# A graph network with the adjacency matrix built in batches of 1024 edges instead of 2048

### What does this kernel compute?

```python
src = randint(0, 6250, (100000,))
dst = (6250 * uniform((100000,)) ** 2).astype(int32)    # many edges end at the low nodes
order = argsort(dst); src, dst = src[order], dst[order]
...
x = layernorm(x + L0(x, edge_weight))   # 3 GCN convolutions: segment_sum(h[src] * norm, dst)
x = layernorm(x + L1(x))                # 2 SAGE convolutions: mean over the neighbours
x = layernorm(x + L2(x))                # 5 gated steps: segment_sum((h @ w)[src], dst), then a GRU
x = layernorm(x + L3(x))                # 1 convolution
```

### What was edited?

Eight rows of 128 edges make a batch, not sixteen: 98 batches, not 49, and as many adds as before. In each batch VectorE compares the first three rows (six of sixteen before) and ScalarE the other five (ten before). As a row is compared only with the rows behind it, a batch has 36 blocks of 128 by 128 to compare, not 136. The broadcast copies of the keys have four slots of 1024 keys, not two of 2048. The rest of the diff adapts the order of the batches and what depended on their odd number.

```diff
--- before.py
+++ after.py
@@ -31,7 +31,7 @@
 EPS = 1e-5
 ARENA = 49088
 
-TB = 16
+TB = 8
 B = P * TB
 NB = -(-E // B)
 TILES = NB * TB
@@ -50,11 +50,12 @@
 AHEAD = 16
 LAST_TILES = -(-(E - (NB - 1) * B) // P)
 HALF_UP = (CHUNKS + 1) // 2
-ORDER = [NB - 1] + [t - d for t in range(NB - 2, 8, -4) for d in (1, 3, 0, 2)] + [7, 5, 2, 4, 1, 6, 3, 0]
+ORDER = [NB - 1] + [t - d for t in range(NB - 2, 8, -4) for d in (1, 3, 0, 2)] + [7, 5, 8, 2, 4, 1, 6, 3, 0]
 PAD_EDGES = EDGES - E
 PAD_AT = B - PAD_EDGES
 KEY_BIT = 0x50000000
-DVE_ROWS = 6
+DVE_ROWS = 3
+KEY_SLOTS = 4
 
 BANK = 512
 UC = 4
@@ -197,8 +198,6 @@
     psZ, psN, psR = psum[0:NB, 4, 0:P], psum[0:NB, 5, 0:P], psum[0:SPLIT, 6, 0:NB]
     psF, psL = psum[0:1, 7, 0:NB], psum[0:1, 7, P:P + NB]
     Eq = take(P, [2, EQ_SLOT], BF16)
-    end = at[0]
-    at[0] -= EQ_SLOT // 2
     ends = take(P, [2, TILES], I32)
     w, rest = take(P, [TILES], F32), take(P, [TILES], F32)
     cell, tmp = (take(P, [TILES], I32) for _ in range(2))
@@ -207,9 +206,9 @@
     dst_f = take(P, [TILES], F32)
     far, near_ = take(P, [NB], F32), take(P, [NB], F32)
     limits, order = take(NB, [SPLIT], F32), take(NB, [1], F32)
-    at[0] = end
     farthest, nearest, needed, last_of = take(NB, [1], F32), take(NB, [1], F32), take(NB, [SPLIT], F32), take(SPLIT, [1], F32)
-    reach, meets, meets2, landed_by = (take(1, [2, NB], F32) if i == 0 else take(1, [NB - 1], F32) for i in range(4))
+    reach, meets, meets2, landed_by = (take(1, [2, NB], F32) if i == 0 else take(1, [2 * (NB // 2)], F32) for i in range(4))
+    meets, meets2 = meets[:, 0:NB - 1], meets2[:, 0:NB - 1]
     key, flip = (take(P, [TILES], I32) for _ in range(2))
     spare0 = take(P, [2 * TB], I32)
     dlo, dhi = take(P, [TILES], BF16), take(P, [TILES], BF16)
@@ -218,7 +217,7 @@
     power, above, place = take(P, [1], F32), take(P, [1], F32), take(P, [2], I32)
     ramp = take(P, [P], F32)
     pcol = take(P, [1], F32)
-    krow = take(P, [2, B], F32)
+    krow = take(P, [KEY_SLOTS, B], F32)
     ohl, ohv = take(P, [TB, P], F32), take(P, [2, TB, 2, CHUNKS], F32)
     total, more, later = take(P, [3, TB], F32), take(P, [TB], F32), take(P, [TB], F32)
     apart = take(P, [2, (TB - DVE_ROWS) * P], BF16)
@@ -226,7 +225,7 @@
     names = "rows_in edges_in key_used ramps ident_set zero_set key_set keys_out far_set far_turned zones_set row_used " \
             "equal_set own_set apart_set late_rows batch_counted cell_set dve_step merged hot_set dump_zeroed x_pad_set needed_set needed_turned spare_set"
     s = {n: sems(n) for n in names.split()}
-    row_in = [sems(f"row_in{i}") for i in range(2)]
+    row_in = [sems(f"row_in{i}") for i in range(KEY_SLOTS)]
     w_zeroed = [sems(f"w_zeroed{i}") for i in range(2)]
     c_zeroed = [sems(f"c_zeroed{i}") for i in range(2)]
     loaded = persist["loaded"]
@@ -287,11 +286,11 @@
         rows = keys.rearrange("(b e) -> b e", e=B)
 
         def load_keys(b):
-            act.dma_start(krow[:, b % 2, :].bitcast(I32),
-                          rows[b:b + 1, :].to_broadcast([P, B])).then_inc(row_in[b % 2], 16)
-
-        load_keys(0)
-        load_keys(1)
+            act.dma_start(krow[:, b % KEY_SLOTS, :].bitcast(I32),
+                          rows[b:b + 1, :].to_broadcast([P, B])).then_inc(row_in[b % KEY_SLOTS], 16)
+
+        for b in range(KEY_SLOTS):
+            load_keys(b)
         keyf = key.bitcast(F32)
         act.wait_ge(s["key_used"], 1)
         late = TB - DVE_ROWS
@@ -302,7 +301,7 @@
             n = b * late + u
             if n >= 2:
                 act.wait_ge(s["late_rows"], n - 1)
-            act.activation(apart[:, u % 2, 0:(TB - j) * P], krow[:, slot, j * P:], ACT.Square,
+            act.activation(apart[:, n % 2, 0:(TB - j) * P], krow[:, b % KEY_SLOTS, j * P:], ACT.Square,
                            bias=keyf[:, b * TB + j:b * TB + j + 1], scale=-1.0).then_inc(s["apart_set"], 1)
 
         def equality(b, u):
@@ -310,12 +309,12 @@
             j, slot = DVE_ROWS + u, b % 2
             at = row_start(j)
             act.wait_ge(s["apart_set"], b * late + u + 1)
-            act.activation(Eq[:, slot, at:at + (TB - j) * P], apart[:, u % 2, 0:(TB - j) * P], ACT.Relu,
+            act.activation(Eq[:, slot, at:at + (TB - j) * P], apart[:, (b * late + u) % 2, 0:(TB - j) * P], ACT.Relu,
                            bias=one[:, 0:1], scale=-1.0,
                            accum_out=total[:, b % 3, j:j + 1]).then_inc(s["late_rows"], 1)
 
         for b in range(NB):
-            act.wait_ge(row_in[b % 2], 16 * (b // 2 + 1))
+            act.wait_ge(row_in[b % KEY_SLOTS], 16 * (b // KEY_SLOTS + 1))
             if b >= 2:
                 act.wait_ge(s["batch_counted"], b - 1)
             if b >= 3:
@@ -325,10 +324,10 @@
                 if u + 1 < late:
                     distance(b, u + 1)
                 equality(b, u)
-            if b + 2 < NB:
+            if b + KEY_SLOTS < NB:
                 act.wait_ge(s["row_used"], b + 1)
                 act.wait_ge(s["late_rows"], (b + 1) * late)
-                load_keys(b + 2)
+                load_keys(b + KEY_SLOTS)
 
     def gpsimd(pool):
         for to, step in ((ramp, 0), (pcol, 1)):
@@ -429,7 +428,8 @@
                           cell[:, 0:2 * pairs * TB].rearrange("p (b j) -> p b j", j=2 * TB),
                           spare0.unsqueeze(1).to_broadcast([P, pairs, 2 * TB]), ALU.bitwise_xor)
         dve.tensor_copy(persist["dump_idx"], spare0[:, 0:2]).then_inc(s["spare_set"], 1)
-        dve.tensor_tensor(flip[:, 2 * pairs * TB:], cell[:, 2 * pairs * TB:], spare0[:, 0:TB], ALU.bitwise_xor)
+        if NB % 2:
+            dve.tensor_tensor(flip[:, 2 * pairs * TB:], cell[:, 2 * pairs * TB:], spare0[:, 0:TB], ALU.bitwise_xor)
 
         link(dve.tensor_copy(V[:, :, 0], w))
         link(dve.tensor_tensor(rest, w, V[:, :, 0], ALU.subtract))
@@ -457,7 +457,7 @@
             link(dve.tensor_tensor(meets2, reach[:, 1, :NB - 1], reach[:, 0, 1:], ALU.is_le))
             link(dve.tensor_tensor(meets, meets, meets2, ALU.mult))
             link(dve.tensor_scalar(meets, meets, float(PER_BATCH), None, ALU.mult))
-            link(dve.tensor_tensor(meets, meets, landed_by, ALU.add))
+            link(dve.tensor_tensor(meets, meets, landed_by[:, 0:NB - 1], ALU.add))
             dve.tensor_copy(flight, meets).then_inc(flight_set, 1)
 
             link(dve.tensor_reduce(last_of, psR, AX, ALU.max))
@@ -471,12 +471,12 @@
 
         def compare_rows(b, slot):
 
-            dve.wait_ge(row_in[slot], 16 * (b // 2 + 1))
+            dve.wait_ge(row_in[b % KEY_SLOTS], 16 * (b // KEY_SLOTS + 1))
             if b >= 2:
                 dve.wait_ge(s["batch_counted"], b - 1)
             for j in range(DVE_ROWS):
                 at = row_start(j)
-                ins = dve.tensor_scalar(Eq[:, slot, at:at + (TB - j) * P], krow[:, slot, j * P:],
+                ins = dve.tensor_scalar(Eq[:, slot, at:at + (TB - j) * P], krow[:, b % KEY_SLOTS, j * P:],
                                         keyf[:, b * TB + j:b * TB + j + 1], None, ALU.is_equal, ALU.add,
                                         accum_out=total[:, b % 3, j:j + 1])
             ins.then_inc(s["row_used"], 1)
@@ -564,9 +564,11 @@
         batch(0, 0)
         batch(1, 1)
         batch(2, 0)
-        with pe.Fori(1, NB // 2) as i:
+        with pe.Fori(1, (NB - 1) // 2) as i:
             for u in range(2):
                 batch(2 * i + 1 + u, 1 - u)
+        if NB % 2 == 0:
+            batch(NB - 1, 1)
 
     return Programs(sync, scalar, gpsimd, vector, tensor)
```

### Where does the old version spend its time?

The page is one execution under the profiler, slowest core; times in us unless marked ns, Lnnn a source line. Parts: engine busy times, 40 slices in busy tenths (PEclk is TensorE's granted clock), DMA queues, the critical chain, the costliest instruction groups (busy, mean ns, idle before and its releaser), DMA issues.

```text
span 5212.9 us, 74403 instructions
## 1 busy us (share of the span) xinstructions
PE 4741.0 (91%) x25659; PEld 2551.9 (49%) x25659; DVE 1575.9 (30%) x2987; ACT 1364.7 (26%) x2522; POOL 2487.3 (48%) x1708
## 2 busy tenths in 40 slices
PE   4555555899999999999999999999999999999999
PEld 3555555444444444444555445444444444444444
DVE  9999999100000000100241003113021030220742
ACT  7999999100000111111110003112021020110410
POOL 4888888888888888888888800000000000000100
PEclk7655565999999999999999999999999999999999
DMA  9999998899999999999899985775867858668477
GB/s 345 345 338 336 330 342 234 234 326 293 298 265 296 294 285 308 267 299 287 249 266 264 296 285 178 256 255 176 299 206 231 277 165 294 215 216 286 139 239 249
DMA packets 792330, 1402.63 MB, mean 269 GB/s; under 512 B 268308, under 2 KB 513000, under 8 KB 760808
## 3 DMA queue, kind: packets, MB, share of 16 engines
q1 hardware_dynamic: 552012, 1342.89, 77.9%
q0 software_dynamic: 225792, 0.70, 8.0%
q10 hardware_dynamic: 14364, 56.99, 2.9%
HBM read 1160.09 MB, written 240.26 MB: 269 GB/s over the span
## 4 chain that ended last, share of the span: by engine, by line
PE 79%; ACT 15%; DMA 2%; DVE 2%; issue 1%; ACTq 0%; DVEq 0%; SPq 0%
PE psum L1069 67%; ACT arena L313 7%; ACT arena L305 7%; DMA arena<-W_adj 2%; PE psum L1017 2%; PE psum L1019 2%; PE psum L1024 1%; PE psum L1021 1%; PE psum L1126 1%; PE psum L1001 1%; DVE arena L479 1%; PE psum L559 0%; PE psum L1049 0%; PE psum L553 0%; PE psum L997 0%
## 5 line engine op out<-in xcount | busy, mean ns | idle before, releaser
L1069 PE MATMUL psum<-arena 128*128 128x512 f16 (+3 forms) x14014 | 3666.3, 422 | 16.4 <-ACT arena L1472 8.9
L1069 PEld LDWEIGHTS psum<-arena 128*128 (+2 forms) x14014 | 1669.6, 123 | 1955.6 <-issue 869.5
L605 POOL DMA_INDIRECT W_adj<-arena x784 | 1215.3, 1550 | 281.4 <-issue 241.2
L605 POOL DMA_INDIRECT C_adj<-arena x784 | 1217.5, 1553 | 242.1 <-issue 242.1
L876 POOL TENSOR_TENSOR arena<-arena 128x512 f32 (+1 forms) x13 | 21.7, 1672 | 1692.5 <-DVE arena L1672 1692.5
L479 DVE TENSOR_SCALAR_CACHE_REDUCE arena<-arena 128x2048 bf16<-128x2048 f32 (+5 forms) x294 | 571.9, 2006 | 0.0
L553 PE MATMUL psum<-arena 128*128 (+1 forms) x6664 | 211.2, 166 | 380.6 <-ACT arena L313 301.6
L305 ACT ACTIVATE arena<-arena 128x1280 bf16<-128x1280 f32 (+4 forms) x490 | 426.7, 880 | 40.8 <-ACT arena L313 27.6
L313 ACT ACTIVATE arena<-arena 128x1280 bf16<-128x1280 bf16 (+4 forms) x490 | 424.2, 866 | 0.0
L553 PEld LDWEIGHTS psum<-arena 128*128 128x128 bf16 x6664 | 207.0, 104 | 388.3 <-issue 349.4
L1948 DVE COPY arena<-psum 128x512 f32<-128x512 f32 (+1 forms) x39 | 23.2, 652 | 1006.9 <-PE psum L1126 1006.9
(11 more groups left out here) (281 smaller groups left out, 2485.2 us busy)
## 6 DMA issues: line engine op xcount, KB each, us to landing
arena<-C_adj SPq DMA_DIRECT2D x653, 384.0 KB, 3.8
arena<-C_adj SPq DMA_DIRECT2D x441, 512.0 KB, 4.6
arena<-W_adj SPq DMA_DIRECT2D x196, 1024.0 KB, 5.1
arena<-W_adj SPq DMA_DIRECT2D x163, 768.0 KB, 4.4
arena<-C_adj SPq DMA_DIRECT2D x294, 288.0 KB, 3.5
arena<-W_adj SPq DMA_DIRECT2D x98, 832.0 KB, 5.4
W_adj<-arena SPq DMA_DIRECT2D x24, 3200.0 KB
W_adj<-arena SPq DMA_DIRECT2D x24, 3072.0 KB
```

Of the source, the lines that this page charges most:

```text
L605: return pool.indirect_dma_start(table, bass.IndirectOffsetOnAxis(idx[:, t:t + 1], 0), values[:, of:of + 1], None, compute_op=ALU.add)
L1069: ins = pe.matmul(psum[:, bank + b, 0:width], lhs, ring[:, slot, offset + b * BANK:offset + b * BANK + width], start=begin and part == 0, ...
```

### How fast was the old version?

| what | before |
|---|---|
| time, median of 3 runs (lowest, highest) | 5218.61 us (5210.43, 5218.62) |
| the profiled execution: time; span | 5214.81 us; 5212.9 us |
| TensorE, busy time and share of the span | 4741.0 us, 91% |
| ScalarE compares, square (L305) and ReLU (L313): count each; busy; mean of one | 490; 426.7 and 424.2 us; 880 and 866 ns |
| VectorE compares (L479): count; busy; mean of one | 294; 571.9 us; 2006 ns |
| GpSimd adds (L605) into W_adj; into C_adj: busy; mean of one | 1215.3 us; 1217.5 us; 1550 ns; 1553 ns |
| granted TensorE clock, 300 to 500 us; 1500 to 1600 us | 0.59; 1.00 |

### What was predicted before the run?

The adds' end was taken as the limit: 29 us earlier, less 5 for batch ends and 8 at batch 36, gives about 16; TensorE resumes at 1535 instead of 1563 us, gaining some 30: 5187 us, range 5160 to 5211.

### Did it help?

Run time stayed within half a per cent, down by 0.29%.

| what | before | after |
|---|---|---|
| time, median of 7 runs each (lowest, highest) | 5212.88 us (5206.65, 5218.62) | 5197.37 us (5194.74, 5202.16) |
| span of the profiled execution | 5212.9 us | 5200.4 us |
| ratio to the time before, with its 95% interval | | 0.9971 (0.9960 to 0.9983) |

The change made the kernel 15.5 us faster, half of what was forecast, inside the range. The profiled executions differ by 12.5 us.

What follows compares the result with a forecast made beforehand.

Steps and rivals of the forecast that it cites:

- the end of the adds caps the gain: First pass's last sweep: it needs all GpSimd adds, so their end, not the comparisons', limits the gain to some 30 us.
- Off the path: Build of the matrices: comparisons end about 150 us earlier, most of it not on the path.
- some 12 us of work in hand: Before the last sweep: TensorE's backlog lasted to about 1563 us, some 12 us after the last adds could land.
- the term for the adds' end: GpSimd's adds into W_adj: they end about 16 us earlier, near 1528 us.
- a wait of 14.63 us ahead of the third batch: GpSimd's adds: the 14.63 us it waited ahead of the third batch go with the change.
- the forecast 44 us: Start of GpSimd's adds: first batch's indices ready near 44 us instead of 57.87 us.
- batch 36: GpSimd's adds: comes near 585 instead of 1150 us, needs all of W_adj zeroed, taken to cost 8 us.
- The 49 more batch ends: GpSimd's adds: the additional batch ends give back about 5 us.
- the 29 us forecast for the earlier start and the third batch's wait: GpSimd's adds: start near 44 instead of 57.87 us, plus 14.63 us of waiting gone, 29 us together.
- The pace of the comparisons: Build, at ScalarE's pace: under 8.8 us a batch, estimated 7 us, about 150 us off the build's end.
- The feared stall on the adds of the batch before last: GpSimd while zeroing fills the queues: 0.8 us in each of 55 batches, ending at 5232 us; slower had chance 0.08.

### Why was the prediction right in its direction and limit, and wrong in its size?

The forecast was a gain of some 30 us, from 5218.61 us (the median of three runs) to 5187 us; measured were 15.5 us, from 5212.88 to 5197.37 us (medians of seven).

The main cause of the outcome: halving the batch ended the comparisons earlier and with them moved TensorE's first pass forward by about 40 us (the first load of the pass was issued at 889.62 instead of 930.34 us), but the last sweep of that pass needs all adds of GpSimd into the weight matrix, and these ended only 2.2 us earlier. Before the change they landed with TensorE still at earlier work. TensorE used up that slack and then waited 21.0 us ahead of the last sweep, so that 13.1 us remained at the end of the pass. With one row of adds in eight left out the changed kernel took 5173.67 us, 24 us less; with one in sixteen left out the kernel before took 5211.34 us against 5212.2 us, no less. So the change moved the limit from TensorE's own work and its loads to the adds, and the gain is the slack between them plus the little by which the adds ended earlier.

Point by point:

- That the end of the adds caps the gain, and not the end of the comparisons, was right; the two kernels with adds left out show it. Off the path the comparisons were not: with one row of adds in eight left out the changed kernel was 38.5 us faster than the kernel before, of 41 us by which they ended earlier.
- That TensorE had some 12 us of work in hand when the last add could land was about right. Of the 13.1 us by which the sweep ended earlier, 2.2 us are the adds' earlier end; by difference the rest, 11 us, is that slack. Two other traces give the same: with two key slots instead of four the last add was issued 8.3 us earlier than before the change and the sweep ended 19.4 us earlier; with the zeroed zones counted from the top column it was 14.7 and 25.1 us. That leaves 11.1 and 10.4 us.
- The step that failed is the term for the adds' end, put 16 us earlier, near 1528 us; it came 2.2 us earlier (8.3 us in the kernel with two key slots, which took the same time in the median; what moves it between executions was not tested). The forecast took a wait of 14.63 us ahead of the third batch as a wait for comparisons, which smaller batches would end. It was a wait for zeroed columns. The trace of before showed it: the wait ended on the instruction that stands behind the zone wait and ahead of the index wait, and the third batch's indices had been written long before. The columns are zeroed in zones of 256, and by the program SyncE's queue stores the next zone when the one before has landed; it did so at 134.03 us, 0.12 us before GpSimd went on. These lines show it, first the indices and the store of before, then the indices of after:

```profile
94.72 0.17 DVE L516 TENSOR_TENSOR arena<-arena 128x16 int32<-128x16 int32 x1
...
134.03 5.68 SPq L260 DMA_DIRECT2D W_adj<-arena  x1
```

```profile
40.89 0.17 DVE L516 TENSOR_TENSOR arena<-arena 128x8 int32<-128x8 int32 x1
...
50.84 0.17 DVE L516 TENSOR_TENSOR arena<-arena 128x8 int32<-128x8 int32 x1
...
59.12 0.17 DVE L516 TENSOR_TENSOR arena<-arena 128x8 int32<-128x8 int32 x1
```

- Before, GpSimd took up the third batch at 134.15 us, 39 us after its indices were ready. After, indices were ready at 41, 51 and 59 us and GpSimd began those batches at 47.07, 71.31 and 92.16 us, when two, three and four zones were zeroed. So the waits ahead of the second and third batch stayed (14.8 us in all; before, 2.48 and 14.63 us), and the first add was issued at 47.7, not at the forecast 44 us: the indices were ready at 41 us, but the first two zones had landed only at 46.94 us. With the zones counted from the top column, which asks for 128 zeroed columns less in each of these batches, the third batch began at 79.63 us, the last add was issued 12.5 us earlier and the kernel took 5189.16 us, 8 us less.
- The other terms of the same sum: batch 36, which needs all of the matrix zeroed, was forecast to wait 8 us and did not wait; it was reached at 609 us, and the last zeroing was issued at about 540 us. (With one row of adds in eight left out the same batch came at 545 us and waited 15.2 us.) The 49 more batch ends, forecast at 5 us, cost about that, 0.1 us each. Pauses of up to 5 us, which come every 112 adds in both kernels, and other short delays inside batches took about 5 us more in the changed one; the forecast had no term for them. What the pauses are was not tested; with one row of adds in sixteen left out of the kernel before, they do not show.
- Added up: the 29 us forecast for the earlier start and the third batch's wait came to 12.2 us (the 33rd add was issued at 122.64 instead of 134.86 us); 5 us went to the batch ends and 5 us to the delays inside batches, which leaves 2.2 us. So 17 us were forecast that did not come and 5 us of cost were left out, and the 8 us forecast at batch 36, which did not come either, made up for a part of it: that was luck.
- The pace of the comparisons was mis-sized: forecast about 7 us a batch and 150 us off their end, measured 8.78 us a batch and 41 us off their end (888.0 instead of 928.7 us). The forecast bounded ScalarE alone. With the shorter comparisons the batch is paced by a chain of TensorE's matmuls (5.0 us, at a granted clock of 0.51 in 300 to 500 us), VectorE's merge and its one-hots, one behind the other. Two such batches take 17.6 us, hardly less than the 18.2 us that a batch of twice the rows took before (put at 17.4 us in the forecast). That it cost nothing here is argued, not tested: the queue waits 27.5 us for the comparisons, but later 44.8 us for the adds.
- The feared stall on the adds of the batch before last did not show: behind the third batch no batch boundary costs more than 0.6 us, and the typical one costs 0.1 us.
- The change of the key slots from two to four does nothing for the time: with two slots the changed kernel took 5196.08 us.

### What carries over to other kernels?

Before an upstream stage is made faster, find what else must be done by the point where its product is needed, and when that ends: here the adds ended hardly earlier, and the gain was mostly the slack ahead of them. A wait of an in-order engine is put down to its cause by the instruction that it stands ahead of and by the time at which each of the things waited for was ready; here the ready indices (94.89 us) against the start (134.15 us) tell zeroing from comparisons. An experiment that takes away a part of the suspected limit, in both kernels, shows at once whether it is one: 24 us in one of them, nothing in the other.

### What did the runs show of the hardware?

Busy shares over the whole span hid the limit. In the changed kernel, by stretches of time (us, length, busy us with the number of instructions for TensorE, its weight loads, VectorE, ScalarE and GpSimd, then the granted clock, the DMA share and GB/s):

```profile
1500.00:1520.00 20.00, 20.00 (x47) 8.77 (x47) 0.00 (x0) 0.00 (x0) 17.25 (x13) 1.00 0.34 48
1520.00:1550.00 30.00, 8.88 (x18) 3.48 (x17) 0.00 (x0) 0.00 (x0) 25.31 (x19) 0.69 0.37 57
1550.00:1570.00 20.00, 20.00 (x45) 8.65 (x44) 0.00 (x0) 0.00 (x0) 16.89 (x12) 0.95 1.14 368
```

GpSimd is busy 48% of the span and TensorE 91%, and still GpSimd holds the end of the pass: between 1520 and 1550 us TensorE works 8.88 us of 30 and the transfers fall to 57 GB/s. The Trainium skill (Perfetto Trace Analysis, Identifying the Most-Contended Engine) has the engine of highest occupancy optimized first, with TensorE's headroom judged by its MFU (matmul work as a share of peak) and the busy share of its weight loads. The Trainium skill adds (Perfetto Trace Analysis, Optimization Strategy) that this engine can change over time. This trace agrees with the second: over the span GpSimd's 48% are no more than the 48% of TensorE's weight loads, and in this stretch GpSimd is what the pass waits for.

In the same lines the granted clock is 0.69 of full speed in the stretch with the wait of 21.0 us, a mean over the two levels (1.2 and 2.4 GHz), and 0.95 in the next; the 96 matmuls of the last sweep then take 42.77 us, 0.45 us each, against 0.43 us before, so the wait's cost beyond itself is small, some 1.6 us.

An indirect add of 128 cells takes GpSimd 1.55 us and a gap of 0.30 us, while the zeroing fills the transfers (348 GB/s from 100 to 300 us) as in the stretch where they fall to 57 GB/s. The last one lands 3.00 us after the start of its issue. The Trainium skill (DMA: Bandwidth & Descriptors, Anatomy of one DMA — SWDGE (gpsimd) path) puts a fixed cost of about 2.0 us on such a transfer, most of it completion; the 3.00 us, with 1.55 us of GpSimd's own time in them, are of that order.
